# Writing out a loop over pairs of blocks, and splitting the late weights over two blocks

### What is the reference?

```python
q, k, v = split_heads(x @ wq + bq), split_heads(x @ wk + bk), split_heads(x @ wv + bv)   # 8 heads of 48
attn = softmax(q @ k.T * 48 ** -0.5 + adj[:, None], axis=-1)
y = rmsnorm(x + (attn @ v) @ wo + bo, alpha1, gamma1)
y = rmsnorm(y + silu(y @ w1 + b1) @ w2 + b2, alpha2, gamma2)                              # w1: 384 x 1536
out = layernorm(x + y)
```

### Which lines change?

All 35 steps are written out, so the loop and its register arithmetic are gone, and every semaphore value and address is a constant. Of the 14 late chunks, eight are loaded and split in step 0 and six in step 1. A chunk now comes after every second head, on GpSimd as on the pair of ScalarE and VectorE: four each in step 0, three each in step 1. ScalarE and VectorE are changed at the corresponding places as GpSimd is below.

```diff
-        def run(eng, work):
-            for i in range(3):
-                work(i, i % 2, **ahead(i))
-            with eng.Fori(3, NBLK - 2, 2) as i:
-                work(i, 1, **ahead(3))
-                work(i + 1, 0, **ahead(3))
-            for i in range(NBLK - 1, NBLK + 3):
+        def run(work):
+            for i in range(NBLK + 3):
                 work(i, i % 2, **ahead(i))
...
-                if first(i):
-                    for c in range(EARLY, NCHUNK):
+                if at(i, 0):
+                    for c in range(EARLY, EARLY + 8):
+                        load_chunk(c)
+                if at(i, 1):
+                    for c in range(EARLY + 8, NCHUNK):
                         load_chunk(c)
...
                 if c0:
                     normalise(i, 0, 0)
-                if first(i):
-                    split_weights(EARLY + 1)
...
                 if c0:
                     normalise(i, 0, 1)
-                if first(i):
-                    split_weights(EARLY + 3)
+                    if at(i, 0):
+                        split_weights(EARLY + 1)
+                    if at(i, 1):
+                        split_weights(EARLY + 9)
...
                 if c0:
                     normalise(i, 1, 1)
-                if first(i):
-                    split_weights(EARLY + 7)
+                    if at(i, 0):
+                        split_weights(EARLY + 3)
+                    if at(i, 1):
+                        split_weights(EARLY + 11)
...
                     normalise(i, 2, 1)
-                if first(i):
-                    split_weights(EARLY + 11)
+                    if at(i, 0):
+                        split_weights(EARLY + 5)
+                    if at(i, 1):
+                        split_weights(EARLY + 13)
...
                     normalise(i, 3, 1)
+                    if at(i, 0):
+                        split_weights(EARLY + 7)
```

More of the change, by code:

```diff
@@ L154, in first, with at @@
             return isinstance(b, int) and b == 0
+        def at(i, n):
+            return isinstance(i, int) and i == n
         chunks = [("wq", 0), ("wk", 0), ("wv", 0)] + [("wo", n) for n in range(WO_CHUNKS)] \
@@ L312, in _ @@
                 sp.dma_start(tile, dram.partition_broadcast(P)).then_inc(const_in, 16)
-            run(sp, work)
+            run(work)
             sp.wait_ge(out_dma, 16 * NBLK)
@@ L426, in work @@
                     normalise(i, 1, 0)
-                if first(i):
-                    split_weights(EARLY + 5)
                 if nx:
@@ L447, in work @@
                     normalise(i, 2, 0)
-                if first(i):
-                    split_weights(EARLY + 9)
                 if c0:
                     normalise(i, 2, 1)
-                if first(i):
-                    split_weights(EARLY + 11)
+                    if at(i, 0):
+                        split_weights(EARLY + 5)
+                    if at(i, 1):
+                        split_weights(EARLY + 13)
                 if c2:
@@ L460, in work @@
                     normalise(i, 3, 0)
-                if first(i):
-                    split_weights(EARLY + 13)
                 if c0:
@@ L489, in _ @@
             pool.tensor_tensor(gb2_bc[:, :], gb2_bc[:, :], xg[:, 0, :], ALU.add).then_inc(const_done, 1)
-            run(pool, work)
+            run(work)
         @block.scalar
@@ L586, in work @@
                     exponentials(i, 0, 0)
-                if first(i):
-                    weights_high(EARLY + 0)
                 if c2:
@@ L593, in work @@
                     exponentials(i, 0, 1)
-                if first(i):
-                    weights_high(EARLY + 2)
+                    if at(i, 0):
+                        weights_high(EARLY + 0)
+                    if at(i, 1):
+                        weights_high(EARLY + 8)
                 if c3:
@@ L611, in work @@
                     exponentials(i, 1, 0)
-                if first(i):
-                    weights_high(EARLY + 4)
                 if c2:
@@ L618, in work @@
                     exponentials(i, 1, 1)
-                if first(i):
-                    weights_high(EARLY + 6)
+                    if at(i, 0):
+                        weights_high(EARLY + 2)
+                    if at(i, 1):
+                        weights_high(EARLY + 10)
                 if c1:
@@ L630, in work @@
                     exponentials(i, 2, 0)
-                if first(i):
-                    weights_high(EARLY + 8)
                 if c1:
@@ L637, in work @@
                     exponentials(i, 2, 1)
-                if first(i):
-                    weights_high(EARLY + 10)
+                    if at(i, 0):
+                        weights_high(EARLY + 4)
+                    if at(i, 1):
+                        weights_high(EARLY + 12)
                 if c0:
@@ L655, in work @@
                     exponentials(i, 3, 0)
-                if first(i):
-                    weights_high(EARLY + 12)
                 if nx:
@@ L662, in work @@
                     exponentials(i, 3, 1)
+                    if at(i, 0):
+                        weights_high(EARLY + 6)
                     ctx_second(i, 2, 0, o)
@@ L679, in _ @@
             act.wait_ge(const_done, 1)
-            run(act, work)
+            run(work)
         @block.vector
@@ L807, in work @@
                     reciprocals(i, 0, 0)
-                if first(i):
-                    weights_low(EARLY + 0)
                 if c3:
@@ L819, in work @@
                     reciprocals(i, 0, 1)
-                if first(i):
-                    weights_low(EARLY + 2)
+                    if at(i, 0):
+                        weights_low(EARLY + 0)
+                    if at(i, 1):
+                        weights_low(EARLY + 8)
                 if c1:
@@ L839, in work @@
                     reciprocals(i, 1, 0)
-                if first(i):
-                    weights_low(EARLY + 4)
                 if c3:
@@ L853, in work @@
                     reciprocals(i, 1, 1)
-                if first(i):
-                    weights_low(EARLY + 6)
+                    if at(i, 0):
+                        weights_low(EARLY + 2)
+                    if at(i, 1):
+                        weights_low(EARLY + 10)
                 if c2:
@@ L873, in work @@
                     reciprocals(i, 2, 0)
-                if first(i):
-                    weights_low(EARLY + 8)
                 if c0:
@@ L881, in work @@
                     reciprocals(i, 2, 1)
-                if first(i):
-                    weights_low(EARLY + 10)
+                    if at(i, 0):
+                        weights_low(EARLY + 4)
+                    if at(i, 1):
+                        weights_low(EARLY + 12)
                 if c0:
@@ L906, in work @@
                     reciprocals(i, 3, 0)
-                if first(i):
-                    weights_low(EARLY + 12)
                 if c2:
@@ L914, in work @@
                     reciprocals(i, 3, 1)
+                    if at(i, 0):
+                        weights_low(EARLY + 6)
                 if c2:
@@ L943, in _ @@
                 qk_low(0, 0, which)
-            run(dve, work)
+            run(work)
         @block.tensor
@@ L1149, in _ @@
             qk(0, 0, 0, (proj_l, 0))
-            run(pe, work)
+            run(work)
 _INS = ["x", "x_t", "adj"] + ["L0_gnn_" + n for n in (
```

### What did one profiled run look like?

The page is one execution under the profiler, slowest core; times in us unless marked ns, Lnnn a source line. Parts: engine busy times, 40 slices in busy tenths (PEclk is TensorE's granted clock), DMA queues, the critical chain, the costliest instruction groups (busy, mean ns, idle before and its releaser), DMA issues.

```text
span 1832.6 us, 41302 instructions
## 1 busy us (share of the span) xinstructions
PE 1742.8 (95%) x13184; PEld 1689.5 (92%) x13184; DVE 1198.2 (65%) x3062; ACT 1125.0 (61%) x3118; POOL 1052.2 (57%) x1560
## 2 busy tenths in 40 slices
PE   5799999999999999999999999999999999999996
PEld 4799999999999999999999999999999999999986
DVE  5566766666676676666667666666766767666654
ACT  4566656666666566656666566666656656666653
POOL 5756555555565555564665555655565655555553
PEclk8899999999999999999999999999999999999999
DMA  7111111111111101111101111111111111110000
GB/s 191 51 33 33 33 35 41 36 34 33 35 33 42 36 24 38 38 34 36 41 26 33 36 40 36 35 33 35 39 37 36 33 35 33 34 41 27 27 18 27
DMA packets 56109, 70.46 MB, mean 38 GB/s; under 512 B 6160, under 2 KB 55056, under 8 KB 55824
## 3 DMA queue, kind: packets, MB, share of 16 engines
q1 hardware_dynamic: 55824, 67.00, 12.0%
HBM read 54.41 MB, written 12.58 MB: 37 GB/s over the span
## 4 chain that ended last, share of the span: by engine, by line
PE 87%; DVE 6%; issue 3%; ACT 1%; POOL 1%; SPq 1%; DMA 0%; DVEq 0%; POOLq 0%; ACTq 0%
PE psum L949 23%; PE psum L951 23%; PE psum L950 23%; PE psum L1001 6%; PE psum L1018 4%; PE psum L1019 3%; PE psum L987 2%; DVE x L779 2%; PE psum L989 1%; PE psum L991 1%; PE psum L1042 1%; DVE ctx_s L740 1%; DVE pt_l L686 1%; DMA xg<-in_L_gnn_b_dram 0%; DVE x L775 0%
## 5 line engine op out<-in xcount | busy, mean ns | idle before, releaser
L344 POOL TENSOR_SCALAR prob<-prob,rrec 128x256 f32<-128x256 f32 x512 | 284.5, 568 | 264.1 <-DVE rrec L729 260.1
L949 PE MATMUL psum<-x1t_h,w_h 128*128 128x256 f32 x1152 | 334.6, 290 | 4.4 <-ACT sil L560 4.4
L951 PE MATMUL psum<-x1t_h,w_l 128*128 128x256 f32 x1152 | 326.2, 283 | 0.0
L950 PE MATMUL psum<-x1t_l,w_h 128*128 128x256 f32 x1152 | 326.1, 283 | 0.0
L528 ACT ACTIVATE pt_h<-psum 128x512 fp32r<-128x512 f32 x256 | 153.9, 601 | 245.8 <-PE psum L1001 198.4
L401 POOL TENSOR_SCALAR g_h<-sil 128x512 fp32r<-128x512 f32 x192 | 136.3, 710 | 250.4 <-DVE sil L764 237.5
L949 PE MATMUL psum<-w_h,g_h 128*128 128x384 f32 x768 | 266.3, 347 | 1.2 <-DVE g_l L686 1.2
L951 PE MATMUL psum<-w_h,g_l 128*128 128x384 f32 x768 | 257.9, 336 | 0.0
L950 PE MATMUL psum<-w_l,g_h 128*128 128x384 f32 x768 | 257.6, 335 | 0.0
L521 ACT ACTIVATE prob<-prob,nmax 128x256 f32<-128x256 f32 x512 | 255.9, 508 | 0.9
L559 ACT ACTIVATE tnh<-psum,hb 128x256 f32<-128x256 f32 x384 | 182.8, 476 | 90.7 <-PE psum L951 86.1
(11 more groups left out here) (118 smaller groups left out, 5257.1 us busy)
## 6 DMA issues: line engine op xcount, KB each, us to landing
xt_raw<-in_x_t_dram SPq DMA_DIRECT2D x32, 384.0 KB, 3.2
xs<-in_x_dram SPq DMA_DIRECT2D x32, 384.0 KB, 3.1
xg<-in_x_dram SPq DMA_DIRECT2D x32, 384.0 KB, 3.2
out_dram<-x SPq DMA_DIRECT2D x32, 384.0 KB, 2.5
nadj<-in_adj_dram SPq DMA_DIRECT2D x32, 256.0 KB, 2.7
late<-in_L_gnn_w_dram SPq DMA_DIRECT2D x12, 384.0 KB, 3.5
stage<-in_L_gnn_wq_dram SPq DMA_DIRECT2D x1, 576.0 KB, 3.9
stage<-in_L_gnn_wk_dram SPq DMA_DIRECT2D x1, 576.0 KB, 6.8
```

Of the source, the lines that this page charges most:

```text
L344: last = pool.tensor_scalar(part, part, rrec[:, QT * m + q:QT * m + q + 1], 0.0, ALU.mult, ALU.add)
L949: pe.matmul(o, ah, bh, start=start, stop=False)
L950: pe.matmul(o, ah, bl, start=False, stop=False)
L951: return pe.matmul(o, al, bh, start=False, stop=stop)
```

### How long did it take before?

| | before |
|---|---|
| median of 3 runs | 1835.18 us (1832.21 to 1835.49) |
| the profiled execution: its time / its span | 1834.41 us / 1832.6 us |
| mean granted TensorE clock, share of full speed | 0.986 |
| TensorE matmul busy | 1742.8 us (95%) |
| VectorE busy | 1198.2 us (65%) |
| ScalarE busy | 1125.0 us (61%) |
| GpSimd busy | 1052.2 us (57%) |
| chain that ended last, by engine | TensorE 87%, VectorE 6%, issue 3%, ScalarE 1%, GpSimd 1% |

### What happened to the run time?

Run time went down by 2.7%.

| | before | after |
|---|---|---|
| median | 1835.12 us (1832.21 to 1835.49) | 1785.98 us (1783.5 to 1787.62) |
| ratio to before | | 0.9734 (95% interval 0.9718 to 0.9751) |
| span of the profiled execution | 1832.6 us | 1781.5 us |
| mean granted TensorE clock | 0.986 | 0.995 |

A forecast was written before the change was run, and what follows sets the result against it. The prediction took TensorE to set the pace through the whole loop, with GpSimd holding step 0 between 40 and 60 us. It summed 24 + 14 + 2 = 40 us less, giving 1795 us, between 1782 and 1811.

The forecast's parts named there:

- The gap at the turn: First transposes of each loop pass: TensorE waits 13 times for nothing the profile shows; all 24.2 us go.
- The clock behind the turn: Behind the loop's turns: TensorE's lower granted clock goes too, about 1.1 us for one turn, 14 us for 13.
- The smooth stream once it is written out: Rest of TensorE's stream: issued as smoothly as steps already written out, 20.00 us busy in 20 us at clock 1.00.
- The rival: Every step: longer stream stalls as at a turn, 59 us replacing 38 us saved, about 1854 us; slower given 0.04.
- The split of the weights: Steps 0 and 1: three chunks leave step 0, up to 8 us; step 1 gives most back, 2 us net.
- the start to hang on GpSimd: Step 0, 40 to 60 us: GpSimd busy 19.51 of 20 us, TensorE 12.17, so the step hangs on GpSimd.
- otherwise nearly always busy: Loop outside its turns: TensorE nearly always busy, so all 24.2 us of gaps lie on the path.

### Why was the prediction right, and what its sum left out?

The main cause: each turn of the hardware loop stopped TensorE, which sets the pace, and put the engines out of step for the step that followed. With the loop kept and only the weights split over two blocks the kernel took 1832.46 us; with that split and a loop of 2 passes in place of 14 it took 1787.79 us, 3.7 us less for each of 12 turns taken away; with all written out 1785.98 us.

**The gap at the turn, forecast 24 us: right.** TensorE waited 13 times for nothing that the profile shows, 24.2 us in all, and those waits are gone. With TensorE's instruction stream alone written out and the loop kept on the other engines, the kernel took 1808.44 us, 27 us less than before. The values that a loop computes from its register cost nothing that can be seen: in the loop of 2 passes they were all still computed, and its steps took 53.5 or 53.6 us like the written-out ones, but for the one with the turn and the first one behind the entry and behind the turn. Instruction transfers come with the turn: 137 packets on one queue in the kernel before, 105 when everything or TensorE's stream alone is written out, and TensorE starts again 1.56 to 1.81 us behind the end of the last of them. That TensorE waits for them is likely, and no run tests it. The Trainium skill, "Advanced Engine Details and Errata", section "Control Flow Timing", gives about 108 ns for a compare-and-branch; the gaps in the trace, 1.58 us and more, are not explained by that alone.

**The clock behind the turn, forecast 14 us: the right mechanism, but priced nearly twice too high.** The forecast spread the loss over 13 turns at 1.1 us each, from a clock of 0.99 over 300 us in the loop. Behind two of the three turns that bear on that stretch the clock had fallen, but it fell behind only 5 of all 13. The 4.3 us behind these five ran at a mean of 0.60 to 0.65, a mix of the clock's two levels, 1.2 and 2.4 GHz, and the other eight at full clock. From mark to mark TensorE was busy for 55.3 to 55.4 us in the five steps and 53.8 us in the eight, so the lower clock cost some 1.5 us each, 7.6 us in all. A turn also made TensorE busy for 0.26 us longer at full clock (53.8 against 53.55), 3.4 us for 13, which no term of the sum had and no run explains. With 1.2 us in the step ahead of the last mark and 0.7 us in the steps of the loop without a turn, this is 12.9 of the 13.0 us by which TensorE's busy time in the middle of the program fell. (A mark is the first transpose of x1 in a step; the middle lies between the first and the last mark.)

**The smooth stream once it is written out: right.** The rival, that a longer stream would stall for its instructions in every step, did not happen: from 600 to 900 us TensorE is busy for 300.00 us at full clock, and every step takes 53.55 us. The written-out kernel even moved fewer instruction packets, 105 and 78 on the two queues against 137 and 148.

**The split of the weights, forecast 2 us: not settled.** Alone it gave 4 us, with an interval of 1.5 to 6.6 us, which holds the forecast. The profiles don't show where: the first transposes of x1 moved from 93.5 to 90.6 us with the whole change, but came at 93.6 us with the split alone. The forecast took the start to hang on GpSimd. With the split alone TensorE did wait 4.1 us less for GpSimd's probabilities there (9.9 to 5.8 us), but 2.7 us more for VectorE's low part of the keys (5.6 to 8.3 us).

**What the sum left out: 11 us in the middle of the passes.** The prediction took TensorE to be otherwise nearly always busy in the loop. It also waited 0.8 us for `pt_l`, the low part of the transposed probabilities, once in every pass, 14 times, 11.4 us, in the step that has no turn: there it took 54.4 us in place of 53.55. The stretch of the loop from 600 to 900 us had shown it: TensorE was idle for 6.50 us there, and its two gaps at a turn (1.89 and 2.16 us) account for 4.05 us only. VectorE's multiplication of x by alpha2 took 3.27 us in that step, while GpSimd worked without a pause nearly until it ended, and the split of `pt_l` came 0.9 us later than in the written-out kernel. With nothing changed but GpSimd's two additions to xg, put behind its last splits of ctx, these waits were gone and the kernel took 1815.30 us, 20 us less; 11 of these are the waits, and the rest lies behind the turns, where none of 13 stretches ran at the lower clock any more. What spared the clock there stays open. The Trainium skill, "SBUF — State Buffer", section "SBUF: two separate sides", says that a VectorE instruction with two operands in SBUF and a GpSimd instruction that reads SBUF contend for one pair of ports, and that the one that starts first holds the pair for its whole instruction while the other is blocked. The trace agrees that VectorE is held, 3.27 us against 0.58; here it was held through several instructions of GpSimd in a row. In the loop of 2 passes the wait came twice, once behind the entry and once behind the turn, so it came with the passes. GpSimd's run began 0.07 us after VectorE's split of the keys where VectorE came second, and 0.17 us after it in the written-out kernel, where VectorE slipped in; why the engines stand 0.1 us closer in the first step of a pass was not settled.

So the terms add up: in the middle of the program 24.2 us of gaps, 11.4 us of waits for `pt_l` and 13.0 us of busy time are gone, 48.6 us, against the 48.1 us that it became shorter (other idle time rose by 0.5 us). The turns were forecast at 38 us, gap and clock together, and the steps that hold them took 35.2 us more than written-out ones (24.2 + 3.4 + 7.6). The 11.4 us that were left out are more than the 9 us by which the forecast of 40 us fell short of the measured 49 us. That the total still came near is in part luck: the clock, priced some 6 us too high, made up for half of what was left out.

### What carries over to other kernels?

A turn of this hardware loop cost the engine that sets the pace a pause of 1.58 to 2.16 us. Such a turn should be priced by the difference between a step with a turn and a written-out one, mark to mark (here 1.8 to 3.9 us), not by the pause alone. Here two long passes gave nearly all that writing out gave, 1787.79 us against 1785.98 us. Short, regular waits for another engine that stand next to it in the list of waits belong in the sum as well: a wait that comes as often as the loop has passes is likely to be part of the loop's price. The idle time of a stretch should be accounted for in full before a term is left out. Where VectorE has an operation with both operands in SBUF on the way to what the pacing engine waits for, as here, GpSimd work that nobody waits for yet is worth trying behind it: moving two additions gave 20 us here.

### What did the runs show of the hardware that was not expected?

- The lower clock behind a gap is not set by the length of the gap alone: it came after gaps of 1.84, 1.97, 2.08, 2.12 and 2.16 us and not after one of 2.05 us in before, nor after any of 13 gaps of 1.75 to 1.92 us in the kernel with the additions put later.
- A VectorE multiplication of 128 x 384 elements, 0.56 us when undisturbed, was held for up to 3.27 us through several GpSimd instructions in a row.
- ScalarE's own turn of the loop shows as 1.61 to 2.03 us of idle time for nothing in the profile, 13 times, like TensorE's, in the kernel where TensorE's stream alone is written out. In the kernel before it shows no such wait.
- In the kernel before, the end of the gap followed the last 16 KB instruction packet on queue q8 by 1.56 to 1.81 us in all 13 turns, whether that packet had ended 0.18 us before the gap began or 0.49 us into it.
